# An earlier transpose of the third residual group in the last feed-forward block, and a shifted order around it

### Which function is being tuned?

```python
def _ffn(x, g, be, W1, b1, W2, b2):
    y = _layernorm(x, g, be)
    y = jax.nn.silu(y @ W1 + b1)
    y = y @ W2 + b2
    return y + x
...
    xr = _ffn(x, g1, be1, W1a, b1a, W1b, b1b)
    y = xr * dcwhz
    y = _ffn(y, g2, be2, W2a, b2a, W2b, b2b)
...
def _L1_ffn_ref(hidden_states, w_router, w_gating, w_gate, w_up, w_down):
    x = hidden_states
    router_probs = jax.nn.softmax(jnp.einsum('bsh,he->bse', x, w_router), axis=-1)
    gate_weights = jax.nn.softmax(jnp.einsum('bsh,he->bse', x, w_gating) / GATE_TEMP, axis=-1)
    g = jnp.einsum('bsh,ehf->ebsf', x, w_gate)
    u = jnp.einsum('bsh,ehf->ebsf', x, w_up)
    h = jax.nn.silu(g) * u
    expert_out = jnp.einsum('ebsf,efh->ebsh', h, w_down)
    cw = router_probs * gate_weights
    cw = cw / (jnp.sum(cw, axis=-1, keepdims=True) + 1e-09)
    out = jnp.einsum('ebsh,bse->bsh', expert_out, cw)
    return out
...
    x = x + _L1_xattn_ref(...)
    x = x + _L1_ffn_ref(_layernorm(x, axis=-1), ...)
```

### Which lines change?

It moves work within the lists of three engines, and moves two buffers.

- TensorE: the turn of L2 moves from the end of block (B, 3) to just behind its first down product, and the router's products for the first 8 token tiles from behind ffn_up 3 to behind ffn_down 1. The point between(7) goes.
- VectorE: spread and roots of L2 stand together, ahead of ffn_low of column block 1; last_even(2) moves ahead of ffn_low of column block 3 and of router_shift. In superstep 1 of the first expert, last_odd parts 4 and 5 move ahead of hidden block 2 and its two half sums.
- ScalarE: normalise L2 moves ahead of the silu of column block 1, the three high parts of weight chunk 1 ahead of that of column block 2, and turned L2 ahead of that of column block 3.
- The buffers cH3 and cwc begin 384 and 512 bytes lower.

```diff
@@ buffers @@
-        cwc = at("cwc", [P, E1, NT], F32, start["cw2"] + 512)
+        cwc = at("cwc", [P, E1, NT], F32, start["cw2"])
...
-                                         (start["wS"] + 8 * CW, start["wS"] + 12 * CW), (start["sc0"] + 384, start["dcw"] + 8 * CW))):
+                                         (start["wS"] + 8 * CW, start["wS"] + 12 * CW), (start["sc0"], start["dcw"] + 8 * CW))):
...
@@ VectorE @@
             ffn_low("B", 3, 0)
             block_out("B", 2)
+            spread("L", 2)
+            roots("L", 2)
             ffn_low("B", 3, 1)
-            spread("L", 2)
             ffn_low("B", 3, 2)
-            roots("L", 2)
+            last_even(2)
             ffn_low("B", 3, 3)
             router_shift(5, 0, 8, 1)
-            last_even(2)
             block_out("B", 3)
...
                 hidden_rest(e, s, 1)
+                if first and s == 1:
+                    last_odd(3, 4)
+                    last_odd(3, 5)
                 hidden(e, s, 2)
                 half_sum(e, s, 2, 0)
                 half_sum(e, s, 2, 1)
-                if first and s == 1:
-                    last_odd(3, 4)
-                    last_odd(3, 5)
                 hidden_rest(e, s, 2)
...
@@ ScalarE @@
             ffn_silu("B", 3, 0)
+            normalise("L", 2)
             ffn_silu("B", 3, 1)
+            for part in range(3):
+                high(0, 1, part)
             ffn_silu("B", 3, 2)
+            turned("L", 2)
             ffn_silu("B", 3, 3)
-            normalise("L", 2)
-            high(0, 1, 0)
-            turned("L", 2)
-            for part in range(1, 3):
-                high(0, 1, part)
             act.wait_ge(residual_added, 4)
...
@@ TensorE @@
                 ffn_down(kind, g, 3)
-                between(7)
...
-            block("B", 3, {7: ("L", 2)}, 4)
+            block("B", 3, {3: ("L", 2)}, 5)
```

More of the change, by code:

```diff
@@ L245, in build @@
             cR.append(at(f"cR{c}", [P, CW], F32, low))
-        assert end["cL2"] <= end["wL"] and end["cH3"] <= start["cwc"] and end["cwc"] <= end["cw2"] and end["cL0"] == start["cL3"]
+        assert end["cL2"] <= end["wL"] and end["cH3"] <= end["selm"] and end["cL0"] == start["cL3"]
         gU3 = [at(f"gU3{h}", [P, 512], F32, end["cL3"] + 2048 * h) for h in range(2)]
```

### What did one profiled run look like?

How to read it: one execution, slowest core, us unless ns; L and a number is a source line. 1 busy time by engine, 2 the same in 40 slices (tenths; PEclk the granted TensorE clock), 3 DMA queues, 4 the chain that set the end, 5 groups by cost and what they waited for, 6 DMA issues and landing times. The chain is left out here.

```text
span 1692.8 us, 25998 instructions
## 1 busy us (share of the span) xinstructions
PE 1559.7 (92%) x7985; PEld 1276.0 (75%) x7986; DVE 1205.6 (71%) x2226; ACT 872.2 (52%) x1548; POOL 659.8 (39%) x585
## 2 busy tenths in 40 slices
PE   6999986879993888899999999999999999999998
PEld 5796672368882777778888888788788788788787
DVE  6656878636665689767777767767777776876876
ACT  4455332134432357565665665666655655656653
POOL 2453156688805642520540521612613603604400
PEclk9998999889996999999999999999999999999999
DMA  6995012168843211000100201101101101001001
GB/s 197 272 324 220 13 69 96 62 212 258 256 138 118 79 47 75 1 15 32 56 14 32 69 1 51 50 0 50 50 0 50 50 13 56 31 13 56 32 13 51
DMA packets 74493, 136.38 MB, mean 81 GB/s; under 512 B 8592, under 2 KB 52176, under 8 KB 74256
## 3 DMA queue, kind: packets, MB, share of 16 engines
q1 hardware_dynamic: 40544, 92.76, 16.8%
q10 hardware_dynamic: 27696, 25.51, 4.7%
q0 software_dynamic: 6144, 16.79, 3.1%
HBM read 90.93 MB, written 44.11 MB: 80 GB/s over the span
## 5 line engine op out<-in xcount | busy, mean ns | idle before, releaser
L1356 DVE TENSOR_TENSOR gU<-ps,gU 128x512 f32<-128x512 f32 x384 | 255.5, 687 | 72.1 <-PE ps L2568 51.5
L1349 DVE TENSOR_TENSOR eL<-eF,eH 128x512 fp32r<-128x512 f32 x256 | 192.2, 751 | 155.2 <-ACT eH L1830 155.2
L2043 POOL TENSOR_TENSOR cL<-cR,cH 128x384 fp32r<-128x384 f32 x192 | 210.9, 1124 | 225.2 <-ACT cH L1734 225.2
L1814 ACT ACTIVATE gU<-ps 128x512 f32<-128x512 f32 x384 | 223.4, 595 | 100.0 <-PE ps L2568 88.5
L1830 ACT ACTIVATE eH<-eF 128x512 fp32r<-128x512 f32 x256 | 161.3, 630 | 167.9 <-DVE eF L1344 167.5
L2568 PE MATMUL ps<-xTH,cH 128*128 128x512 f32 x512 | 202.6, 396 | 9.3 <-DVE gU L1356 5.3
L2568 PE MATMUL ps<-xTH,cL 128*128 128x512 f32 x512 | 199.9, 390 | 0.0
L2568 PE MATMUL ps<-xTL,cH 128*128 128x512 f32 x512 | 199.9, 390 | 0.0
L2588 PE MATMUL ps<-eH,cH 128*128 128x512 f32 x480 | 186.8, 389 | 0.0
L2588 PE MATMUL ps<-eH,cL 128*128 128x512 f32 x480 | 186.8, 389 | 0.0
L1825 ACT ACTIVATE gU<-gU 128x512 f32<-128x512 f32 x192 | 121.4, 632 | 125.5 <-DVE gU L1356 124.5
(11 more groups left out here) (439 smaller groups left out, 3424.3 us busy)
## 6 DMA issues: line engine op xcount, KB each, us to landing
cR<-in_w SPq DMA_DIRECT2D x32, 768.0 KB, 4.1
slots_in<-eS SPq DMA_DIRECT2D x16, 768.0 KB, 10.5
eS<-in_wr SPq DMA_DIRECT2D x32, 384.0 KB, 3.9
xl<-slots_in ACTq DMA_DIRECT2D x48, 256.0 KB, 3.6
slots_out<-yo ACTq DMA_DIRECT2D x48, 256.0 KB, 2.9
cwB<-expert_weights SPq DMA_DIRECT2D x16, 512.0 KB, 3.4
k_parts<-parts SPq DMA_DIRECT2D x8, 512.0 KB, 5.8
q_parts<-parts SPq DMA_DIRECT2D x8, 512.0 KB, 3.9
```

Of the source, the lines that this page charges most:

```text
L1349: dve.tensor_tensor(eL[:, b, :], eF[:, b, :], f32(eH[:, b, :]), ALU.subtract).then_inc(block_low, 1)
L1356: dve.tensor_tensor(to[:, :], ps[:, 2 + half, :], to[:, :], ALU.add).then_inc(half_summed, 1)
L1814: act.activation(to[:, :], ps[:, half, :], ACT.Identity).then_inc(snap_done, 1)
L2043: last = pool.tensor_tensor(cL[c][:, cols_], cR[c][:, cols_], f32(cH[c][:, cols_]), ALU.subtract)
```

### How long did it take before?

| what | value |
|---|---|
| time, median of 3 runs | 1701.64 us (1694.57 to 1702.09) |
| the profiled execution's own time | 1694.57 us |
| its span in the profile | 1692.8 us |
| TensorE (PE) busy | 1559.7 us, 92% |
| VectorE (DVE) busy | 1205.6 us, 71% |
| ScalarE (ACT) busy | 872.2 us, 52% |
| GpSimd (POOL) busy | 659.8 us, 39% |
| mean granted TensorE clock | 0.97 |

### What was predicted before the run?

TensorE was taken to set the pace, with no idle time from 680.97 to 692.60 us. Stall 6.8, lower clock 2.0, given back 1.6, superstep 2 loss 0.9: 6.8 + 2.0 - 1.6 + 0.9 = 8.1 us, or 1709.5 us, range 1701 to 1717.

### What happened to the run time?

Change in run time: +1.4%.

| | before | after |
|---|---|---|
| time, median of 6 runs | 1699.53 us (1694.57 to 1702.09) | 1722.18 us (1717.52 to 1731.8) |
| ratio, 95% interval | | 1.0136 (1.0112 to 1.016) |
| the profiled execution's own time, and its span | 1694.57, 1692.8 us | 1721.44, 1719.6 us |
| TensorE (PE) busy | 1559.7 us | 1578.9 us |
| mean granted TensorE clock | 0.97 | 0.962 |

The kernel became 1.36% slower, about 23 us, where 8 us had been forecast.

A forecast was written before the change was run, and what follows sets the result against it.

The forecast's parts named there:

- The layout change costs nothing: Buffer starts of cH3 and cwc: moving them was claimed to cost nothing, with no term in the sum.
- The stall in the last feed-forward block: Block (B, 3), behind its first down product: TensorE idles until the normalised rows of L2 are ready, about 6.8 us.
- The lower clock behind the stall: The turn of L2 and the next up product: run at the lower clock level after the idle time, about 2 us.
- 1.6 us given back: Before the first P6, snapshots no longer queue behind copies, 1.30 us; on VectorE 0.3 us more.
- 0.9 us lost on balance: Superstep 2: router's wait of 1.21 us goes, hidden block 2 and half sums come about 2.4 us later; 0.9 us lost.
- The rival of the forecast: Between 693 and 732 us: nearly all 7.4 us of TensorE waits and the clock drop vanish, 1699 us; chance of faster 0.08.

### Why was the prediction wrong?

The change cost 23 us, 1.36% (1.12 to 1.60%), where 8.1 us (0.5%) had been forecast. The largest single cause is one that the forecast priced at nothing: the new start of the buffer cH3, the high parts of weight chunk 3 of each expert. With that start TensorE takes 30.67 instead of 29.92 us for every two supersteps that use this chunk. The two buffer starts alone cost 0.73%, about half of the loss.

- **"The layout change costs nothing": wrong, and the step that failed most.** With the two buffer starts changed alone the kernel took 1710.19 instead of 1700.3 us, ratio 1.0073 (1.0050 to 1.0095), between 8.5 and 16 us; with only cH3 moved by 128 bytes it took 1709.23 instead of 1699.74 us, ratio 1.0056 (1.0034 to 1.0077); and with the full change, but a small buffer moved so that cH3 started on a multiple of 512 bytes from the start of the arena (the block of SBUF in which the kernel places its buffers) again, the ratio fell from 1.0136 to 1.0087.

  Before, each of the eight weight buffers (cH and cL of four chunks) started on such a multiple, and each 128 columns of float32 weights are one row of 512 bytes in a partition. The change put cH3 at 128 bytes above one. The two supersteps that use chunk 3, 132 matmuls, take 30.67 instead of 29.92 us in every profile with cH3 off those multiples, and 29.92 in every profile with it on them (fourth and fifth superstep of experts 1 to 6). Within them, in the kernel after, the matmuls start 224 to 241 ns apart, 100 of the 132 at 231 ns or more, where in the kernel before all were 226 or 227 ns apart, and 17 of the 132 weight loads take 192 ns where all took 187 or 188. This repeats twice per expert, 16 times in all: up to 12 us; the traces show 7.7 to 9.6 us, as other waits in the first supersteps of an expert take up a part.

  Where within TensorE's work the time goes is not shown: the longer loads add up to 0.07 of the 0.75 us, and the matmuls with the unmoved cL3 (231 to 235 ns) and those with weights of chunk 2 between them (227 to 235 ns) are slower too. It is not other engines' use of the buffer: around the pair from 1137.79 to 1168.45 us in the kernel after, the last instruction of ScalarE or GpSimd on a weight chunk ends at 1134.20 us and the next starts at 1187.96 us.

  The Trainium skill, page "SBUF — State Buffer", section "Operand start alignment", asks that a float32 operand start at a multiple of 4 bytes and says that this is about legality and not speed; both places of cH3 meet it, and the traces show the price of speed beside it. The Trainium skill, page "TensorE: Matmul & The Clock Gate", section "LDWEIGHTS (loading the stationary operand)", gives the load time as the number of columns divided by 1.2, in ns; for 128 columns that makes 107 ns, an estimate from that figure. The loads recorded here took 187 or 188 ns, and some after the move 192 ns, so the measured numbers are used.

- **The stall in the last feed-forward block, forecast at 6.8 us: right.** The turn was put behind the first down product, but the rows it transposes come from a chain (statistics, roots, normalisation) that can't start before the block ahead is added up. TensorE stood idle for 7.30 us in front of it. The chain was nearly as computed: roots done 5.9 us after the end of block_out (685.91 to 691.84 us in the trace), where 5.5 had been taken, and normalisation 2.07 us. With the block's order alone the profile had the chain at 4.8 us and the stall at 4.65 us, behind a wait of 2.23 us in front of the first down product.

- **The lower clock behind the stall, forecast at 2 us: right in size.** The transposes took 1.94 us instead of 1.04, and the granted clock was 0.50 for 5.9 us behind the stall. With 40 unused products filling the same stall the clock stayed at 1.00, the transposes took 1.09 us, and the way from there to the first expert product was 2.3 us shorter. This agrees with the Trainium skill, page "TensorE: Matmul & The Clock Gate", section "What's actually happening": the lower level is the default, and activity lifts it. What the sum left out is a second, longer low stretch: 6.8 us behind the router's products, where the profile before showed 3.4. It stayed at 6.8 with the stall filled, so it is not the stall's doing. It was 6.8 too in the run with only cH3 moved by 128 bytes, where this block was untouched, so it may be spread between executions.

- **"1.6 us given back" by the shorter start of the expert phase: right in kind.** With the block's order alone the way from the first expert product to the router's second half was 2.5 us shorter: the wait of 1.30 us in front of the first P6 was gone, and one of 2.56 us had become 1.35. In the stretch behind it 1.9 us were lost again, with the clock low for 10.2 instead of 6.8 us; with the stall filled that was so too, and its cause stays open. All in all the block's order alone cost 6.6 us (ratio 1.0039, 1.0024 to 1.0054), where these terms of the forecast gave 7.2. That the two lie so close is in part luck: the trace has two losses by the clock, 1.7 us behind the router's first products (an estimate: 3.4 us more at half the clock) and these 1.9 us, that the forecast did not have.

- **"0.9 us lost on balance" by the two low parts of last_odd ahead of hidden block 2: mis-sized.** Alone they cost 4.4 us (ratio 1.0026, 1.0005 to 1.0046). The forecast took the delay of hidden block 2 as 2.4 us from the durations before (0.68 and 1.75 us); at the new place the same two subtractions took 1.21 and 2.27 us, and TensorE stood for 3.7 us instead of 0.4; the wait of 1.21 us in front of the router's second half did go. The forecast also had no clock cost for this stall: with these two parts moved alone the clock was low for 13.7 us there, against 6.8 before. In the kernel after, the clock fell during it and the next 5 us ran at the lower level, with matmuls 0.43 instead of 0.23 us apart, so that about half of these 5 us was lost.

- **The rival of the forecast**, that the engines running ahead during the stall would make the later waits of 7.4 us nearly vanish, and the drop of the clock behind the router's products too, came only in part. With the block's order alone these waits fell from 7.4 to 4.9 us. In the kernel after they were 7.0 us, but 3.71 of those are the new stall that the two low parts made. The drop of the clock did not go.

Within their intervals the three parts add up: 0.73% for the layout, 0.39% for the block's order, 0.26% for last_odd, 1.38% together against 1.36% measured. What stays open: whether the weight rows want multiples of 512 or only of 256 bytes. The tried starts lay at 0, 128 and 384 above a multiple of 512, so this isn't told apart. And at which step of TensorE's work a start off those multiples costs time is open, as said above.

### What carries over to other kernels?

Read every number of a diff that moves a buffer, not only the moved work. Where TensorE is the limit for 860 us, 2.5% on every second pair of supersteps (29.92 to 30.67 us) is worth as much as a 7 us stall; keep stationary float32 tiles of 128 columns (the weights that TensorE loads) on multiples of 512 bytes, and look at the spacing of matmuls without waits when a steady part changed though its order didn't. Before a transpose is moved ahead in TensorE's list, follow the chain that makes its input and compare its end with the time at which TensorE gets there, and price the stall with the clock that follows it. A duration taken from one place on VectorE isn't the duration at another: the same subtractions took 0.68 and 1.75 us at one and 1.21 and 2.27 us at the other, where GpSimd was working beside them.

### What did the runs show of the hardware?

- Matmuls of 512 columns with float32 weights ran 226 or 227 ns apart with all weight rows on multiples of 512 bytes from the arena's start. With the rows of one of the eight weight buffers 128 or 384 bytes above one, they ran 224 to 241 ns apart, most of them at 231 ns or more, at the full clock and with no wait, in the supersteps that use it: 30.67 against 29.92 us for two of them, 132 matmuls. The tried starts do not tell multiples of 512 from multiples of 256 bytes.
- Forty products whose results nobody uses, put into a stall of about 7 us, kept the granted clock at 1.00 behind it. The eight transposes behind the stall took 1.09 us with them and 1.94 us without.
- Among the router's products of 16 and 32 columns the granted clock fell to 0.50 though TensorE was busy for all of the 3.40 us before. It stayed there for 6.8 us from 703.30 on in the kernel after; behind the same products it was low for 3.4 us in the profile of the kernel before.
